# Sparse instead of dense experts: rows gathered and scattered by indirect DMA, weights kept on chip

## What was changed

Each row's two experts become 2048 row visits. They are ranked by counting matmuls and placed into blocks of 128 rows, each block of one expert (22 blocks, with unused slots at the end of each expert). Per block GpSimd gathers normalised rows from DRAM and later scatters the outputs to DRAM; each row's two outputs are read back, weighted and added. The eight experts' split weights (W, 16 KB of a partition for each expert) stay in SBUF, over the place of `AT`, which is parked in DRAM and read back behind the sixteenth block. VectorE instead of GpSimd makes the low parts of the weights. The shared expert's hidden layer runs ahead of the blocks and its output behind them.

```diff
+BLKS = (TOP * N + NR * (P - 1)) // P
+PARKED = 2
+        W = at("W", [P, place(NR - 1) + 1, 4 * KD * F], F32R, 0)
...
# SyncE
-                sp.dma_start(AT[:, n // 2, 512 * (n % 2):512 * (n % 2) + 512].bitcast(F32), at_stage[:, n % AT_RING, :])\
-                    .then_inc(at_placed[n % AT_RING], 16)
+                sp.dma_start(at_dram[:, n // 2, 512 * (n % 2):512 * (n % 2) + 512], at_stage[:, n % AT_RING, :])\
+                    .then_inc(at_stored[n % AT_RING], 16)
...
+            sp.wait_ge(yb_done, 2 * NB)
+            for k in range(NB):
+                sp.dma_start(AT[:, k, :].bitcast(F32), at_dram[:, k, :]).then_inc(at_back, 16)
             load_cheb(1)
+            for i in range(YS):
+                sp.wait_ge(scattered[i], 16 * ((BLKS - i + YS - 1) // YS))
             for m in range(NB):
+                for c in range(TOP):
+                    sp.dma_start(mixed[c][:, m, :], y_dram[c * N + m * P:c * N + (m + 1) * P, :]).then_inc(x_ld[m], 16)
...
# GpSimd
+            def gather(b):
+                if b >= XS:
+                    pool.wait_ge(xb_turned, b - XS + 1)
+                nc.gpsimd.indirect_dma_start(xs[:, b % XS, :], None, x_dram, bass.IndirectOffsetOnAxis(from_row[:, b:b + 1], 0))\
+                    .then_inc(gathered[b % XS], 16)
+            def scatter(b):
+                pool.wait_ge(yb_kept, b + 1)
+                nc.gpsimd.indirect_dma_start(y_dram, bass.IndirectOffsetOnAxis(to_row[:, b:b + 1], 0), yb[:, b % YS, :], None).then_inc(scattered[b % YS], 16)
+            for b in range(XS):
+                gather(b)
+            for b in range(BLKS):
+                if b + XS < BLKS:
+                    gather(b + XS)
+                scatter(b)
...
# ScalarE
+            for b in range(BLKS):
+                act.wait_ge(hb_done, b + 1)
+                nc.scalar.activation(hb[:, b % 2, :], bank[(0, 3)[b % 2]][:, 0:F], ACT.Relu).then_inc(hb_kept, 1)
+                if b + 2 < BLKS:
+                    block_hi(b + 2)
+                act.wait_ge(hb_turned, b + 1)
+                copy(hb_hi[:, b % 2, :], bank[4 + b % 2][:, 0:F], hb_hi_done)
+                if b + 4 < NR:
...
+                    expert_hi(b + 4)
...
# VectorE
+            for b in range(BLKS):
+                if b + 2 < BLKS:
+                    block_lo(b + 2)
+                if b:
+                    block_out(b - 1)
+                dve.wait_ge(hb_hi_done, b + 1)
+                nc.vector.tensor_tensor(hb_lo[:, b % 2, :], bank[4 + b % 2][:, 0:F], hb_hi[:, b % 2, :].bitcast(F32), ALU.subtract).then_inc(hb_lo_done, 1)
+                if b + 3 < NR:
+                    for k in range(2):
+                        expert_lo(b + 3, k)
...
+                    dve.wait_ge(x_ld[m], 16 * (1 + TOP))
+                    dve.wait_ge(x_summed, m + 1)
+                    for c in range(TOP):
+                        last = nc.vector.scalar_tensor_tensor(x[:, m, :], mixed[c][:, m, :], pair[:, 3 + c, m:m + 1], x[:, m, :], ALU.mult, ALU.add)
...
# TensorE
+            def weights(where, layer, part, n):
+                width = (F, D)[layer]
+                first = part * 2 * KD * F + layer * KD * F + n * width
+                return W[:, bass.ds(where, 1), first:first + width]
+            def block_hidden(b, where):
...
+                for k in range(KD):
+                    hi, lo = (part[:, b % 2, k * P:(k + 1) * P] for part in (xb_hi, xb_lo))
+                    t.append((hi, weights(where, 0, 0, k)))
+                    t.append((hi, weights(where, 0, 1, k)))
+                    t.append((lo, weights(where, 0, 0, k)))
+                t.append((picks[:, b:b + 1].broadcast_to([BR, P]), b12[:, 0:F]))
+                product(bank[(0, 3)[b % 2]][:, 0:F], t).then_inc(hb_done, 1)
...
+            def place_of(b):
+                return pe.value_load(places[0:1, b:b + 1], min_val=0, max_val=place(NR - 1))
...
+            for b in range(BLKS):
+                block_hidden(b, where[b])
+                if b + 2 < BLKS:
+                    block_turn(b + 2)
+                if b + 1 < BLKS:
+                    where[b + 1] = place_of(b + 1)
+                if b:
+                    block_out(b - 1, where[b - 1])
+                block_hidden_turn(b)
+            block_out(BLKS - 1, where[BLKS - 1])
```

More of the change, by code:

```diff
@@ L67 @@
 ADDED_BY_DMA = 4
-CK = 64 + NE
+NR = NE - 1
+TOP = 2
+CHUNKS = TOP * NB
+BLKS = (TOP * N + NR * (P - 1)) // P
+PARKED = 2
+BR = 64
+XS, YS = 3, 2
 KB = 1024
@@ L78, with place, build @@
 AT_RING = 4
[L81 to L85, removed]
+def place(e):
+    return e if e < PARKED else e + 3
 def turn_bank(i, m):
     return (4 if i == 0 else 6) + m % 2
-def build(nc, x_in, src_in, dst_in, w0_in, bias0_in, wg_in, bg_in, w1_in, b1_in, w2_in, b2_in,
+def build(nc, x_in, src_in, dst_in, w0_in, bias0_in, wg_in, bg_in, w1_in, b1_in, bs1_in, w2_in, b2_in,
           wc_in, bias1_in, wf_in, out):
@@ L198, in build @@
[L198 to L213, removed]
+        W = at("W", [P, place(NR - 1) + 1, 4 * KD * F], F32R, 0)
+        exp_raw = [at(f"exp_raw{e}", [P, 2 * KD * F], F32, 16 * place(e) + 8) for e in range(NR)]
@@ new lines, in build @@
+        hb_hi = at("hb_hi", [P, 2, F], F32R, 48)
+        hb_lo = at("hb_lo", [P, 2, F], F32R, 50)
+        yb = at("yb", [P, YS, D], F32, 52)
+        ws2_hi = at("ws2_hi", [P, FB, D], F32R, 56)
+        ws2_lo = at("ws2_lo", [P, FB, D], F32R, 60)
+        mixed = [at(f"mixed{c}", [P, NB, D], F32, U + 48 + 16 * c) for c in range(TOP)]
+        T = U + 80
+        oh_slot = at("oh_slot", [P, CHUNKS // 2, P, 2], BF16, T)
+        in_blk = at("in_blk", [P, CHUNKS, BLKS], BF16, T + 4)
+        ids = at("ids", [P, CHUNKS, 2, BLKS], BF16, T + 5)
@@ new lines, in build @@
+        gate = at("gate", [P, NB, 8], F32, T + 7)
+        top8 = at("top8", [P, NB, 8], F32, T + 7.25)
+        top8i = at("top8i", [P, NB, 8], U32, T + 7.5)
+        topi = at("topi", [P, TOP, NB], F32, T + 7.75)
+        pos = at("pos", [P, CHUNKS, NR], F32, T + 8)
+        own_pos = at("own_pos", [P, CHUNKS, NR], F32, T + 8.5)
+        cnt_i = at("cnt_i", [P, 2, NR], I32, T + 9)
+        slot = at("slot", [P, CHUNKS], F32, T + 9.125)
+        slot_i = at("slot_i", [P, 3, CHUNKS], I32, T + 9.25)
@@ L217, in build @@
         wc_raw = at("wc_raw", [P, KD, D], F32, U + 112)
-        b = [at(f"b{i}", [P, NB, D], F32, U + 32 - 16 * i) for i in range(2)]
+        bs = [at(f"b{i}", [P, NB, D], F32, U + 32 - 16 * i) for i in range(2)]
         c_hi = [at("c_hi0", [P, NB, D], F32R, U + 48), at("c_hi1", [P, NB, D], F32R, 64)]
@@ L267, in build @@
         at_kept = sem("at_kept")
-        at_placed = [sem(f"at_placed{i}") for i in range(AT_RING)]
+        at_stored = [sem(f"at_stored{i}") for i in range(AT_RING)]
         bt_done = sem("bt_done")
@@ L279, in build @@
         gcn_kept = sem("gcn_kept")
[L280 to L293, removed]
+        ln_var = sem("ln_var")
+        ln_rstd = sem("ln_rstd")
+        ln_norm = sem("ln_norm")
+        ln_turned = sem("ln_turned")
+        ln_hi = sem("ln_hi")
+        ln_lo = sem("ln_lo")
+        iota_kept = sem("iota_kept")
+        rows_stored = sem("rows_stored")
+        gates_done = sem("gates_done")
+        chosen_ready = sem("chosen_ready")
+        ranked = sem("ranked")
+        onehots_ready = sem("onehots_ready")
+        ids_done = sem("ids_done")
+        ids_ready = sem("ids_ready")
+        places_ready = sem("places_ready")
+        b12_zero = sem("b12_zero")
+        b12_ld = sem("b12_ld")
+        b12_hi_done = sem("b12_hi_done")
+        b12_ready = sem("b12_ready")
         deg_rows = sem("deg_rows")
@@ L297, in build @@
         topexp = sem("topexp")
[L298 to L304, removed]
+        exp_ld = [sem(f"exp_ld{e}") for e in range(NR)]
+        exp_hi_done = sem("exp_hi_done")
+        exp_lo_done = sem("exp_lo_done")
+        ws_ld = sem("ws_ld")
+        ws_hi_done = sem("ws_hi_done")
+        ws_lo_done = sem("ws_lo_done")
         h_done = sem("h_done")
         relu_done = sem("relu_done")
-        b1_kept = sem("b1_kept")
         hhi_done = sem("hhi_done")
         hlo_done = sem("hlo_done")
-        moe_done = sem("moe_done")
-        moe_added = sem("moe_added")
+        gathered = [sem(f"gathered{i}") for i in range(XS)]
+        xb_turned = sem("xb_turned")
+        xb_hi_done = sem("xb_hi_done")
+        xb_lo_done = sem("xb_lo_done")
+        hb_done = sem("hb_done")
+        hb_kept = sem("hb_kept")
+        hb_turned = sem("hb_turned")
+        hb_hi_done = sem("hb_hi_done")
+        hb_lo_done = sem("hb_lo_done")
+        yb_done = sem("yb_done")
+        yb_kept = sem("yb_kept")
+        scattered = [sem(f"scattered{i}") for i in range(YS)]
+        shared_done = sem("shared_done")
+        x_summed = sem("x_summed")
+        at_back = sem("at_back")
         spilled = sem("spilled")
@@ L404, in _ @@
[L404 to L408, removed]
```

(302 more changed lines are left out.)

425 lines of the change are left out of this document (198 added, 227 removed).

## What the kernel has to compute

```python
# _L0_ffn_ref: E=8 experts, K=2 chosen per row, D=512, F=256
gate_logits = einsum('sbd,de->sbe', x, Wg) + bg
weights, selected = top_k(gate_logits, K)
weights = softmax(weights)
comb = einsum('sbk,sbke->sbe', weights, one_hot(selected, E))
h = relu(einsum('sbd,edf->sbef', x, W1) + b1)
y = einsum('sbef,efd->sbed', h, W2) + b2
out = einsum('sbe,sbed->sbd', comb, y)
hs = relu(einsum('sbd,df->sbf', x, Ws1) + bs1)
out = out + 1.0 / K * (einsum('sbf,fd->sbd', hs, Ws2) + bs2)
# _L1_gnn_ref: Tx_k = 2 * L Tx_{k-1} - Tx_{k-2}; out = sum_k Tx_k @ weight[k] + bias
```

## Where the time went without the edit

| | |
|---|---|
| time, median of 3 runs | 754.84 us (754.62 to 755.97) |
| profiled execution | 754.64 us, span 752.9 us |
| TensorE busy | 709.8 us, 94%, 3473 matmuls |
| VectorE busy | 376.0 us, 50% |
| ScalarE busy | 192.5 us, 26% |
| GpSimd busy | 229.7 us, 31% |
| TensorE in the chain that ended last | 84% |
| TensorE from 133.9 to 316 us (experts) | 180.97 of 182.10 us busy, granted clock 1.00 |

### Profiler output for the unedited kernel

How to read it: one execution, slowest core, us unless ns; L and a number is a source line. 1 busy time by engine, 2 the same in 40 slices (tenths; PEclk the granted TensorE clock), 3 DMA queues, 4 the chain that set the end, 5 groups by cost and what they waited for, 6 DMA issues and landing times.

```text
span 752.9 us, 9103 instructions
## 1 busy us (share of the span) xinstructions
PE 709.8 (94%) x3473; PEld 577.7 (77%) x3473; DVE 376.0 (50%) x588; ACT 192.5 (26%) x282; POOL 229.7 (31%) x227
## 2 busy tenths in 40 slices
PE   3799999999999999899999999999999999997965
PEld 2688786888888888668888888888888888885851
DVE  7996765633333336767334233233342332345968
ACT  2567345312221222153211111212111112101242
POOL 5544755654434543435200200201002002023312
PEclk9999999999999999999999999999999999998987
DMA  5021400111111200221010100100101001030005
GB/s 197 29 85 58 170 29 28 60 57 56 30 55 56 84 0 0 84 85 57 0 57 1 56 1 0 56 0 0 56 0 44 12 0 56 0 126 28 29 3 111
DMA packets 20440, 34.88 MB, mean 46 GB/s; under 512 B 2075, under 2 KB 6939, under 8 KB 20278
## 3 DMA queue, kind: packets, MB, share of 16 engines
q1 hardware_dynamic: 19830, 33.38, 12.9%
q0 software_dynamic: 576, 1.05, 1.0%
HBM read 24.99 MB, written 5.24 MB: 40 GB/s over the span
## 4 chain that ended last, share of the span: by engine, by line
PE 84%; DVE 8%; issue 3%; ACT 2%; DMA 1%; POOL 1%; DVEq 0%; SPq 0%; POOLq 0%; ACTq 0%
PE bank L1284 81%; PE bank L1298 1%; DMA bias<-bias_in 1%; PE bank L1336 1%; DVE stats L838 1%; DVE oh_rows L882 1%; DVE qtmp_x L1204 1%; DVE oh_cols L882 1%; DVE xq L1209 1%; DVE x L1047 1%; PE bank L1347 0%; ACT xh L627 0%; POOL rstd L498 0%; DVE b L1217 0%; DVE xT_lo L844 0%
## 5 line engine op out<-in xcount | busy, mean ns | idle before, releaser
L1284 PE MATMUL bank<-c_hi,AT 128*128 128x512 f32 x448 | 176.0, 393 | 0.0
L1284 PE MATMUL bank<-c_lo,AT 128*128 128x512 f32 x448 | 175.4, 392 | 0.0
L504 POOL TENSOR_TENSOR wc_lo<-wc_raw,wc_hi 128x2048 fp32r<-128x2048 f32 x8 | 36.9, 4610 | 251.1 <-ACT wc_hi L618 250.5
L618 ACT ACTIVATE c_hi<-b,degs 128x512 fp32r<-128x512 f32 x56 | 40.5, 724 | 272.2 <-DVE b L1093 259.1
L1093 DVE SCALAR_TENSOR_TENSOR b<-bank,degs,b 128x512 f32<-128x512 f32 x56 | 42.0, 750 | 120.8 <-PE bank L1284 116.8
L1284 PE MATMUL bank<-wc_hi,xT_hi 128*128 128x512 f32 x256 | 99.8, 390 | 0.0
L1284 PE MATMUL bank<-wc_hi,xT_lo 128*128 128x512 f32 x256 | 99.6, 389 | 0.0
L1284 PE MATMUL bank<-wc_lo,xT_hi 128*128 128x512 f32 x256 | 99.6, 389 | 0.0
L1284 PEld LDWEIGHTS bank<-c_hi,AT 128*128 128x128 f32 x448 | 85.0, 190 | 17.7
L1284 PEld LDWEIGHTS bank<-c_lo,AT 128*128 128x128 f32 x448 | 84.8, 189 | 17.5
L1088 DVE TENSOR_TENSOR b<-bank,b 128x512 f32<-128x512 f32 x56 | 38.6, 689 | 89.0 <-PE bank L1284 88.9
(11 more groups left out here) (191 smaller groups left out, 1031.2 us busy)
## 6 DMA issues: line engine op xcount, KB each, us to landing
w_raw<-w_in SPq DMA_DIRECT2D x18, 512.0 KB, 3.8
wc_raw<-wc_in SPq DMA_DIRECT2D x8, 1024.0 KB, 5.3
AT<-at_stage SPq DMA_DIRECT2D x16, 256.0 KB, 2.5
x<-x_in SPq DMA_DIRECT2D x8, 256.0 KB, 6.5
x_spill<-x SPq DMA_DIRECT2D x8, 256.0 KB, 2.0
xr<-x_spill SPq DMA_DIRECT2D x1, 2048.0 KB, 8.0
out<-b SPq DMA_DIRECT2D x8, 256.0 KB, 2.3
w_raw<-w_in SPq DMA_DIRECT2D x1, 1024.0 KB, 6.2
```

The costliest lines, as they stand in the source:

```text
L504: nc.gpsimd.tensor_tensor(out_lo, raw, hi.bitcast(F32), ALU.subtract).then_inc(done, 1)
L618: nc.scalar.activation(out_ap, in_ap, ACT.Copy, scale=scale).then_inc(done, 1)
L1284: return nc.tensor.matmul(out_ap, lhsT, rhs, start=start, stop=stop)
```

## Expected

TensorE was taken to bound the kernel; up to the first recurrence step, 22 + 103 + 3 + 11 + 34 + 5 = 178 us would replace 225 us, giving 708 us, range 684 to 738 us.

## Measured

The kernel now needs 10.7% more time.

The kernel got slower: 836.71 us (median of 4 runs, 832.78 to 837.79) against 754.73 us for the kernel before in the same measurement, a ratio of 1.107 (95% interval 1.104 to 1.111). The profiled execution took 836.82 us, with a span of 835.1 us.

The account below looks back on a forecast made before the run.

Parts of the forecast that it names:

- the sum for the blocks: Expert stage: 22 blocks at 4.7 us each, 103 us in all, replacing 768 dense matmuls or 174 us.
- a block's work on TensorE: Each expert block: 256-column products 1.6 us, 512-column products 1.6 us, transposes 0.65 us, together 3.9 us.
- the register read and the split weights: Before each block a register read adds some 0.4 us; early blocks also wait for split weights; 4.7 us used.
- The price of an indirect issue: GpSimd in each block: two indirect issues, about 0.9 us each if they cost what a plain one does.
- both stay below that: Per block, VectorE's two and a half 0.69 us passes and GpSimd's two 0.9 us issues stay below TensorE's 4.7 us.
- The rival that the prediction named: Blocks: a gather or scatter holds GpSimd 3.5 us, not 0.9; 7 us a block, 154 us, kernel 759 us; slower 0.06.
- The serial parts: Around the blocks: 22 us after the gate for one-hot building and first gather; behind them 3, 11, 34 and 5 us.
- 3 + 11 + 34 + 5: Behind the blocks: drain 3 us, shared output 11, row-block passes plus last transposes and product 34, scaling 5.
- the drain and the shared expert's output: After the last block: 3 us of drain, then 11 us of shared output.
- the weighted sums, the layer norm and the first products: After shared output: weighted sums, statistics and low part 27 us, last transposes and product 7 us; 34 us.
- the last step: Before the first recurrence step: 5 us of scaling.

## Review

### Why the prediction was wrong

The prediction was 708 us (684 to 738), faster with a chance of 0.92. It came out at 836.7 us.

**What was right: the sum for the blocks, in part by luck.** The prediction priced a block's work on TensorE at 3.9 us and allowed 4.7 us a block with the register read and the split weights, 103 us in all. With each scatter issued two gathers later and all else as in the change, the blocks took 103 us. The terms were off: a block is 4.51 us of unbroken TensorE work, 0.6 us more than priced, the register reads don't show in it, and there were 23 blocks, not 22 ((2048 visits + 8 times 127 unused slots) / 128). The errors cancelled. The price of an indirect issue, 0.9 us taken from a plain one, was right: medians of 0.97 us for a gather and 0.99 us for a scatter.

**The step that failed: "both stay below that".** The prediction compared each engine's work per block with TensorE's and concluded that TensorE sets the pace. It checked what GpSimd does in a pass, 2 us, and not what it waits for. Gathers and scatters share GpSimd's queue and went out there in program order: from the second on, each gather in the loop followed 0.3 us behind the issue of a scatter. The scatter of block b waits for that block's output; the gather of block b + 4 stands behind it, and TensorE's program has the transposes of block b + 4 ahead of the output of block b + 1. So each output needs a gather that was issued only after the output before it, and every pass pays in a row:

| station of a pass | us |
|---|---|
| output product, TensorE | 3.40 |
| copy out, VectorE, and the hand-over | 0.97 |
| scatter issue, GpSimd, and the step to the next | 1.29 |
| gather, issue to landing | 3.2 to 3.5 |
| transposes, TensorE | 1.12 |
| sum, as in the trace | about 10.1 |

From the first block's product to the last block, the blocks took 214.6 us (160.4 to 375.0 us) where 103 were expected: 112 us of the 129 us by which the forecast missed. The three gather buffers don't help: the gathers behind a scatter waited for no buffer, only for their place in the queue.

**The main cause is the order alone.** With each scatter put one gather later in GpSimd's queue, the same DMAs and the same work took 734.5 us instead of 836.7 us. That 102 us is more than the whole loss of 82 us against the kernel before: without it the change is a gain of 20 us (ratio 0.973, interval 0.969 to 0.976), and with two gathers of lead 30 us in one run.

**A second loss rode on the first.** In the blocks TensorE's granted clock was 0.74 on average, and the output product took 3.40 us, against 2.08 us in the same loop with the clock at 1.00. TensorE sat idle for 2.8 to 3.7 us of a usual pass, waiting for a gather. With idle matmuls in that wait the clock was 1.00, the pass 8.6 us and the kernel 810.2 us, so 26 us of the 102 were the clock's. That the block's short products would lower the clock by themselves was the rival, and it is out: with the queue reordered the same products ran 57 us on end at 1.00. The section "HAM oscillation — how this bites in real kernels" of the page "TensorE: Matmul & The Clock Gate" of the Trainium skill describes a loop in which a DMA wait in each pass lowers the clock again and again; the trace agrees, with 0.74 in the loop that waits and 1.00 where idle matmuls or the reordered queue kept TensorE at work.

**The rival that the prediction named had the wrong mechanism.** It had a gather or scatter hold GpSimd for 3.5 us, which would have made 759 us. Only the very first gather held it that long (3.52 us); the median issue took 0.97 us for a gather and 0.99 us for a scatter. It is a gather's data that arrive 3.4 us (median) after the issue began. The section "DMA Instruction — SWDGE (GPSIMD)" of the page "Perfetto Trace Analysis" of the Trainium skill says that the profile's end of such an instruction is the end of writing the descriptors, not of moving the data. The trace agrees, and the prediction had used the 0.91 us of an issue and no row for the landing.

**What was mis-sized by less.** The serial parts were put at 22 us ahead of the blocks and 53 us behind them (3 + 11 + 34 + 5). They measured 25.6 and 66 us in the run with two gathers of lead. Ahead, the first gather alone took 8.7 us to land. Behind, the drain and the shared expert's output took 19.2 us instead of 14 (its 56 products with the biases ran for 16.1 us, where 11 us is what 48 cost at 0.227 us); the weighted sums, the layer norm and the first products took 37.7 us instead of 34; and the last step, from the final product of the first round at about 319 us to the recurrence at 328 us, 9 us instead of 5. These 17 us are why even the best order, in its one run, stays above 708 us.

### What to carry over

Before a loop's pace is put down to its busiest engine, walk its waits once around: for each engine's in-order queue, ask which instruction stands behind one that waits for the end of the loop. Loads that should run ahead must not stand behind stores of late results in one queue; if they share it, put the store behind later loads (here one load of lead was worth 102 us, and a second some 10 us more in one run), and count buffers only when that is settled. Where a loop has such a wait, add to its price what TensorE's clock loses in it.

### What the runs showed of the hardware

- An indirect DMA of 128 rows of 2 KB occupied GpSimd for 0.97 us (gather from DRAM) or 0.99 us (scatter to DRAM), about as much as a plain one of the same size (0.86 to 1.18 us); it landed 3.4 and 2.7 us after issue (medians of 23 in the kernel after). A gather took 7.9 us while the count matrix was read back, and the first one 8.7 to 9.5 us while expert weights were loaded.
- In a loop whose passes of about 10 us each held an idle stretch of about 3 us, TensorE's granted clock was 0.74 on average; it moved between 0.50 (1.2 GHz; from 176 to 180 us, behind 4.67 us without a matmul) and 1.00 (2.4 GHz; from 262 to 267 us). Useless matmuls in the waits paid: with 456 of them the clock was 1.00 and the kernel 26 us faster.
- Thirteen products of 256 columns took 1.74 us at a clock of 1.00, 0.134 us each, against 0.227 us for one of 512 columns in the kernel before: half the columns cost 59% of the time.
